# Attention row sums folded on GpSimd instead of accumulated by ScalarE

### What is the reference?

```python
h = _L0_tok_ref(x, emb_weight, proj_weight, scale)
h = h + _L0_attn_ref(_layernorm(h), mask, W_qk, W_v, W_out, b_out, conv)
h = h + _L0_ffn_ref(_layernorm(h), w_gate, w_up, w_down)
...
dots = jnp.einsum('bhid,bhjd->bhij', q, k) * SCALE
bias = conv[:, dist]
attn = jax.nn.softmax(dots + bias[None], axis=-1)
out = jnp.einsum('bhij,bhjd->bhid', attn, v)
```

### Which lines change?

ScalarE's exponentials lose their accumulated output. GpSimd adds the upper half of each row of 128 exponentials to the lower, three times (64, 32, 16 columns left), for all 8 heads at once; VectorE sums the last 16 columns and inverts as before. On GpSimd the folds stand behind the gathers of the slot, and in slot 0 ahead of the residual with the output bias. `sums` has one buffer, `fold` two.

```diff
--- before.py
+++ after.py
@@ -404,7 +404,8 @@
         lg = sb("lg", [P, 2, H, P], F32)
         row_max = sb("row_max", [P, 2, H], F32)
         pT = sb("pT", [P, 2, H, P], F32)
-        sums = sb("sums", [P, 2, H], F32)
+        fold = sb("fold", [P, 2, H, P // 2], F32)
+        sums = sb("sums", [P, H], F32)
         inv_sum = sb("inv_sum", [P, H], F32)
         inv_wide = sb("inv_wide", [P, 2, H * DV], F32)
         inv_T = sb("inv_T", [P, DT * P], F32)
@@ -436,6 +437,8 @@
         mixed = sem("mixed")
         inverted = sem("inverted")
         widened = sem("widened")
+        folded = sem("folded")
+        summed = sem("summed")
         inv_copied = sem("inv_copied")
         o_normed = sem("o_normed")
         projected = sem("projected")
@@ -739,8 +742,7 @@
                     b = (s + 1) % 2
                     act.wait_ge(maxed, n)
                     for q in range(H):
-                        last = act.activation(lg[:, b, q, :], lg[:, b, q, :], ACT.Exp, bias=row_max[:, b, q:q + 1],
-                                              accum_out=sums[:, b, q:q + 1])
+                        last = act.activation(lg[:, b, q, :], lg[:, b, q, :], ACT.Exp, bias=row_max[:, b, q:q + 1])
                     last.then_inc(exped, 1)
                 if is_seq(n - 2):
                     act.wait_ge(mixed, n - 1)
@@ -824,12 +826,23 @@
                 pool.wait_ge(rstd2_step, G * 2 + 1)
                 pool.tensor_tensor(t["rstd"][:, bass.ts(G, GS)], var2[:, :], a["minus_half"][:, :], ALU.pow).then_inc(rstd2_step, 1)
 
+            def fold_probs(n, b):
+
+                pool.wait_ge(exped, n)
+                wait(pool, summed, n - 2)
+                half, quarter, eighth = P // 2, P // 4, P // 8
+                pool.tensor_tensor(fold[:, b, :, :], lg[:, b, :, 0:half], lg[:, b, :, half:P], ALU.add).then_inc(folded, 1)
+                pool.wait_ge(folded, 3 * n - 2)
+                pool.tensor_tensor(fold[:, b, :, 0:quarter], fold[:, b, :, 0:quarter], fold[:, b, :, quarter:half],
+                                   ALU.add).then_inc(folded, 1)
+                pool.wait_ge(folded, 3 * n - 1)
+                pool.tensor_tensor(fold[:, b, :, 0:eighth], fold[:, b, :, 0:eighth], fold[:, b, :, eighth:quarter],
+                                   ALU.add).then_inc(folded, 1)
+
             def slot(g, s, par):
                 n = g * GS + s
                 if s == 0 and is_seq(n + GS):
                     rstd_of_h(g + 1)
-                if s == 0 and is_seq(n + GS):
-                    add_bias(g + 1)
                 if is_seq(n + 3 * GS):
 
                     if s == 1:
@@ -840,6 +853,10 @@
                         gather(1 - par, s)
                 if s == 3 and is_seq(n - 4):
                     rstd_of_h2(g - 1)
+                if is_seq(n - 1):
+                    fold_probs(n, (s + 1) % 2)
+                if s == 0 and is_seq(n + GS):
+                    add_bias(g + 1)
 
             def front0():
                 rstd_of_h(0)
@@ -907,6 +924,7 @@
                     dve.wait_ge(scores, n + 1)
 
                     wait(dve, p_turned, n - 1)
+                    wait(dve, folded, 3 * n - 5)
                     dve.tensor_tensor(lg[:, b, :, :].rearrange("p (u q) j -> p u (q j)", u=2), ps_s[:, :, :],
                                       a["bias"][:, :, :, :].rearrange("p u q j -> p u (q j)"), ALU.add).then_inc(biased, 1)
                 if is_seq(n - 3):
@@ -929,9 +947,11 @@
                 if is_seq(n - 3):
                     dve.wait_ge(stats2, n - 2)
                 if is_seq(n - 1):
-                    dve.wait_ge(exped, n)
+                    dve.wait_ge(folded, 3 * n)
+                    dve.tensor_reduce(sums[:, :], fold[:, 1 - b, :, 0:P // 8], AX_X, ALU.add).then_inc(summed, 1)
+                    dve.wait_ge(summed, n)
                     dve.reciprocal(inv_sum[:, :].rearrange("p (a u) -> p a u", u=2),
-                                   sums[:, 1 - b, :].rearrange("p (u a) -> p a u", u=2)).then_inc(inverted, 1)
+                                   sums[:, :].rearrange("p (u a) -> p a u", u=2)).then_inc(inverted, 1)
                     dve.wait_ge(inverted, n)
                     dve.tensor_copy(inv_wide[:, 1 - b, :].rearrange("p (h d) -> p h d", d=DV),
                                     inv_sum[:, :].unsqueeze(2).to_broadcast([P, H, DV])).then_inc(widened, 1)
```

### What does the profiler show before the change?

How to read it: one execution, slowest core, us unless ns; L and a number is a source line. 1 busy time by engine, 2 the same in 40 slices (tenths; PEclk the granted TensorE clock), 3 DMA queues, 4 the chain that set the end, 5 groups by cost and what they waited for, 6 DMA issues and landing times.

```text
span 1040.7 us, 18380 instructions
## 1 busy us (share of the span) xinstructions
PE 867.2 (83%) x5732; PEld 510.9 (49%) x5732; DVE 837.9 (81%) x1282; ACT 722.9 (69%) x1579; POOL 201.8 (19%) x221
## 2 busy tenths in 40 slices
PE   4477777777777777773999999999979999499998
PEld 4344444444444444442344444444424444288887
DVE  4767888888888888875477768899988999978885
ACT  1368888888888888882233338888879999634332
POOL 4433333333333331100000002333310000000000
PEclk9989999999999999996899999999989999799999
DMA  7000000000000000000476778888856666747762
GB/s 231 9 6 26 26 27 25 25 25 25 25 25 25 25 26 22 21 21 27 139 256 218 249 251 281 265 283 278 286 170 191 195 200 199 278 160 238 248 216 76
DMA packets 62117, 138.43 MB, mean 133 GB/s; under 512 B 22208, under 2 KB 33792, under 8 KB 61952
## 3 DMA queue, kind: packets, MB, share of 16 engines
q1 hardware_dynamic: 59600, 135.64, 38.3%
q0 software_dynamic: 2048, 2.10, 1.0%
q10 hardware_dynamic: 432, 0.22, 0.1%
HBM read 65.59 MB, written 68.16 MB: 129 GB/s over the span
## 4 chain that ended last, share of the span: by engine, by line
PE 32%; DMA 7%; ACT 4%; DVE 4%; issue 3%; POOL 2%; SPq 1%; DVEq 0%; POOLq 0%; ACTq 0%
PE ps_c L1617 19%; PE ps_c L1263 12%; DMA work<-gate_scratch 6%; POOL work L1357 2%; ACT work L1316 1%; ACT work L1319 1%; DVE big L1395 1%; ACT wgate_hl L1322 1%; DMA work<-level_scratch 1%; SPq L1176 1%; DVE big L1420 0%; DVE xq_hl L1464 0%; DMA work<-work 0%; DMA level_scratch<-work 0%; DVE wgate_hl L1402 0%
## 5 line engine op out<-in xcount | busy, mean ns | idle before, releaser
L1617 PE MATMUL ps_c<-xq_hl,wup_hl 128*128 (+1 forms) x1152 | 255.4, 382 | 11.8 <-DVE amax L1390 6.0
L742 ACT ACTIVATE lg<-lg,row_max 128x128 f32<-128x128 f32 x512 | 197.4, 390 | 0.1
L1617 PEld LDWEIGHTS ps_c<-xq_hl,wup_hl 128*128 128x128 f16 x1152 | 111.6, 98 | 154.6 <-DVE amax L1390 11.9
L1263 PE MATMUL ps_c<-wdown_hl,work 128*128 128x256 f16 x1152 | 127.5, 274 | 7.5 <-DVE work L1471 7.5
L613 PE MATMUL ps_probs<-ident,lg 128*128 128x128 f32 x512 | 71.9, 285 | 73.2 <-ACT lg L742 73.1
L1617 PE MATMUL ps_c<-xq_hl,wgate_hl 128*128 (+1 forms) x576 | 127.0, 384 | 7.0 <-DVE xq_hl L1375 7.0
L1263 PEld LDWEIGHTS ps_c<-wdown_hl,work 128*128 128x128 f16 x1152 | 113.4, 98 | 21.6 <-issue 7.8
L1285 ACT COPY big<-ps_c 128x1536 f32<-128x1536 f32 x32 | 46.1, 1440 | 100.3 <-PE ps_c L1617 97.9
L1329 ACT CAST work<-xq_hl 128x1536 f16<-128x1536 int16 x32 | 47.1, 1472 | 81.8 <-DVE xq_hl L1464 81.8
L613 PEld LDWEIGHTS ps_probs<-ident,lg 128*128 128x128 f32 x512 | 56.4, 143 | 91.8 <-ACT lg L742 91.8
L742 ACT ACTIVATION_READ_ACCUMULATOR lg<-lg,row_max 128x1 f32 x512 | 97.3, 190 | 0.0
(11 more groups left out here) (189 smaller groups left out, 1472.8 us busy)
## 6 DMA issues: line engine op xcount, KB each, us to landing
gate_scratch<-big SPq DMA_DIRECT2D x32, 768.0 KB, 3.3
work<-gate_scratch SPq DMA_DIRECT2D x32, 768.0 KB, 4.5
level_scratch<-work SPq DMA_DIRECT2D x32, 384.0 KB, 2.5
work<-level_scratch SPq DMA_DIRECT2D x32, 384.0 KB, 3.4
qu_scratch<-work SPq DMA_DIRECT2D x32, 384.0 KB, 2.6
xq_hl<-qu_scratch SPq DMA_DIRECT2D x16, 768.0 KB, 5.6
h_scratch<-big SPq DMA_DIRECT2D x16, 512.0 KB, 2.6
xq_hl<-h_scratch SPq DMA_DIRECT2D x16, 512.0 KB, 6.4
```

The lines of the kernel that those rows point to most:

```text
L742: last = act.activation(lg[:, b, q, :], lg[:, b, q, :], ACT.Exp, bias=row_max[:, b, q:q + 1], accum_out=sums[:, b, q:q + 1])
L1263: last = pe.matmul(ps_c[b % 2][:, s // 2, s % 2 * DM:(s % 2 + 1) * DM], o_hl[:, b % 2, xh, k * GT + s * P:k * GT + (s + 1) * P], t["wdown" ...
L1617: last = pe.matmul(ps[:, f, :], w[:, wh, k, cols], xq[:, xh, k, tok], start=i == 0, stop=i == len(terms) - 1)
```

### What were the times without the change?

| what | us |
|---|---|
| median of 3 runs | 1040.15 |
| the profiled execution: its own time | 1042.52 |
| its span | 1040.7 |
| busy in the window 250 to 350 us: TensorE, VectorE, ScalarE, GpSimd | 78.28, 83.77, 89.17, 35.02 |
| VectorE reciprocal of slot 3, and the same one group later, starts | 265.53, 291.65 |
| VectorE waits for ScalarE's inv_T copy, 150 to 440 us | 33.7 in 45 waits |
| slot 1's last exponential ends, transposes on TensorE start | 275.2, 275.37 |
| GpSimd busy over the span | 201.8 (19%) |

### Faster or slower?

The edit cost 4.1% of the run time.

The changed kernel takes 1083.09 us (median, 1080.85 to 1083.35) against 1039.93 us of the kernel before: a ratio of 1.041, 95% interval 1.040 to 1.043. That is 43 us slower. The forecast was 1055 us.

The account below looks back on a forecast made before the run. VectorE, stalled by GpSimd's queue, was to bound attention at 27.6 us a group, 1.5 more than before: thirteen gathering groups +19 us, the last three -4, sum +15, so 1055 us, range 1028 to 1080.

Parts of the forecast that it names:

- ScalarE's saving: ScalarE's exponentials without the accumulator read: 0.8 to 1.0 us less a slot, some 3.6 us a group.
- The folds' durations: GpSimd's three additions a slot: estimated at 1.28 + 0.74 + 0.47 us, with waits 2.75 us.
- The way to a faster kernel that was named: Folds well under estimate or overlapping the gathers' issue, slot 1 stall about 1 us: 1027 us; faster had chance 0.20.
- The 3.3 us stall between slots 0 and 1: From slot 3's aggregate to slot 1's reciprocal: GpSimd's queue takes 13.3 us, VectorE needs 10.0, so VectorE idles 3.3.
- In slots 2 and 3 this hides.: GpSimd's folds in slots 2 and 3, 2.75 us with waits, were to cost VectorE no stall.
- VectorE's floor: VectorE bounds a group at 23.1 us, plus 0.3 us a slot for the new sum and its wait: 24.3 us.
- the 27.6 us forecast: A gathering attention group: 13.3 us of GpSimd's queue plus 14.3 us for the rest, 1.5 us more than before.
- the 13 groups that gather: Attention groups with gathers: thirteen, together 19 us slower.
- The last three groups: End of attention, without gathers: no stall, a gain of about 1.2 us each, together -4 us.
- Contention would push upward: Contention between GpSimd and VectorE would raise the time above the forecast; no size given.

### Why the forecast had the direction and missed the size

**The main cause.** Attention runs in groups of four slots, one sequence in each. The change gives GpSimd three additions a slot, the folds, and the folds put GpSimd into VectorE's path in two ways at once. GpSimd's 1024-column residual addition, pushed behind the first fold of a group, ran beside the cast and subtraction with which VectorE splits the embeddings x, and held one of them for 2.3 to 2.45 us where it takes 0.29 to 0.43; and the work queued behind it (row numbers, two gathers, the next fold) then let VectorE wait 1.33 us for the second fold. Together they are 3.4 of the 5.7 us by which a group is longer than in the kernel without sums. Moving only the residual into slot 1 took the kernel from 1083.1 to 1060.3 us; moving the gathers behind the fold as well gave 1049.9. Without any row sums, and without the accumulated output, it took 996.65 in a single execution.

**The account, us a group of four slots.** It starts from the kernel without sums. The terms below the first are read in the changed kernel's trace:

| term | us |
|---|---|
| kernel without sums | 23.35 |
| VectorE's sum over 16 columns, 4 * 0.32 | 1.28 |
| a longer gap in front of the bias addition, where the change adds one wait (0.10, 0.11 and 0.11 us in slots 1 to 3, 0.04 in slot 0) | 0.36 |
| VectorE's split held by the residual, 2.45 - 0.42 | 2.03 |
| waits for the fold: slot 1 1.32; slot 2 0.97 in every other group | 1.80 |
| sum; measured | 28.82; 29.04 |

In the kernels with moved orders the hold of the split is replaced by that of the copy behind slot 1's inverse. With the residual in slot 1: 23.35 + 1.28 + 0.36 + 1.50 (copy held) + 1.44 (wait) = 27.93, measured 27.83. With the gathers moved too: 23.35 + 1.28 + 0.36 + 1.25 + 1.09 = 27.33, measured 27.21.

**ScalarE's saving: right, a little under the forecast.** The forecast had 0.8 to 1.0 us a slot; it is 0.73 (eight exponentials in 2.34 us in place of 3.07). The group that VectorE then bounds takes 23.35 us where 23.1 was forecast.

**The folds' durations: right.** 1.28 + 0.74 + 0.47 us was estimated, 1.28 + 0.73 + 0.46 measured. The way to a faster kernel that was named, folds well under the estimate, was thereby closed.

**The 3.3 us stall between slots 0 and 1: the right sum, and more than half of it for another reason.** It was worked out as the length of GpSimd's queue (13.3 us) less VectorE's own work (10.0). Measured are 2.03 held and 1.33 waited, 3.36 together. With the residual left out and powers of the same length in its place, which held no split instruction, the wait in slot 1 was 2.90 us and the time the same (1084.9 us), so in these slots the queue's length would have cost nearly as much without the hold. The agreement to 0.1 us is still partly luck: the hold was not in the sum, and it lengthens the queue too, since the copy of row numbers waits another 0.54 to 0.87 us for the held split.

**The step that failed: "In slots 2 and 3 this hides."** The forecast priced slots 2 and 3 at nothing. In slot 2 VectorE waits 0.97 us for the fold in every other group. The inverse of slot 0 is late by the hold, TensorE's mix waits for it (3.56 us before the one in slot 1), ScalarE waits for the mix (3.40 us), and its exponentials and with them the fold come late for slot 2. What tells the groups with the wait from those without is TensorE's granted clock. Here are two neighbouring groups of the changed kernel, in which GpSimd and VectorE run alike to within 0.02 us from slot 0's inverse on (237.93 and 267.31) until slot 2's fold:

```profile
240.53 1.91 PE L616 MATMUL ps_probs<-ident,lg 128*128 128x128 f32 x8
245.13 2.45 ACT L745 ACTIVATE lg<-lg,row_max 128x128 f32<-128x128 f32 x8
250.38 0.28 DVE L951 TENSOR_REDUCE sums<-fold 128x8 f32<-128x128 f32 x1 [0.97 <-POOL fold L839]
...
269.91 1.54 PE L616 MATMUL ps_probs<-ident,lg 128*128 128x128 f32 x8
273.49 2.45 ACT L745 ACTIVATE lg<-lg,row_max 128x128 f32<-128x128 f32 x8
278.74 0.29 DVE L951 TENSOR_REDUCE sums<-fold 128x8 f32<-128x128 f32 x1
```

In the first, TensorE, idle for 3.67 us before, has a granted clock of 0.50 of full speed (its lower level, 1.2 GHz) for the whole 2.5 us from 240.43 on, and the exponentials start 7.20 us after the inverse. In the second, idle for 3.56 us before, the clock of the same stretch is 0.78, so it rose within it, and they start after 6.18 us. All ten groups from 150 to 420 us follow this: five at 0.50 with the wait, five at 0.70 to 0.78 without. With the residual moved into slot 1 TensorE idled 1.5 to 1.7 us there, the clock was 1.00, and the wait was gone. With the gathers moved as well the clock was 1.00 too; the 1.09 us that VectorE waits in slot 2 there come from the two gathers queued in front of that fold. With the accumulated output kept beside the folds, the clock was 0.50 and the wait stood in every group, and the kernel took 18.5 us more; there ScalarE's own work is longer too. The forecast followed the delay on VectorE and GpSimd alone, and had neither TensorE's wait nor its clock.

**VectorE's floor was set too low.** This term is the larger one. 24.3 us a group was taken for VectorE with the new sum; it is 23.35 + 1.28 + 0.36 = 25.0, 0.7 us more. The longer gap in front of the bias addition was not counted. The edit adds one wait there and nothing else, but no run took that wait out alone, so this cause is argued and not shown. With slot 2's 0.5 us and 0.2 us that the account leaves open, this is the 1.4 us by which a group came out above the 27.6 us forecast. In the profiled executions the part up to slot 51, which is the 13 groups that gather, grew by 35.6 us where 19 were forecast.

**The last three groups: wrong sign.** They were to gain 1.2 us each, since nothing is gathered. But the residual is still there in two of them. In the timeline of VectorE, in the first:

```profile
437.13 2.45 DVE L910 TENSOR_TENSOR x_hl<-x_dup,x_hl 128x256 f16<-128x256 f32 x1
439.51 1.35 DVE L877 TENSOR_SCALAR e_hl<-emb_rows 128x256 f16<-128x256 f32 x1
440.89 0.90 DVE L879 SCALAR_TENSOR_TENSOR e_hl<-emb_rows,e_hl 128x256 f16<-128x256 f32 x1
```

The fold of slot 1 starts there 0.04 us after the residual ends and holds two more instructions. The slots from 52 on took 84.2 us in place of 78.5, 5.8 more where 4 less were forecast. "Contention would push upward" stood in the forecast as a remark, without a price; looking for VectorE instructions under the addition's new place would have given it one.

### What carries over to other kernels?

An idle engine is not a free one: before giving GpSimd work, list what stands behind the new work in its queue, where each piece will now run, and which VectorE instructions run at that time. Here that list would have shown a 2.4 us addition landing on a cast of 0.29 us. A busy share that grows without more instructions is a hold; compare the longest and the usual duration of one instruction. And when the result of the moved work feeds an engine that others wait for in order, follow the delay once round all of them, not only to the engine that waits first. Read the granted clock behind a long idle stretch as well: here the delay came back to VectorE in those groups in which the clock stayed low.

### What did the hardware show?

GpSimd's additions, the residual's 1024 columns and the fold's 512 and 256, held VectorE's cast, copy and tensor_scalar, and its tensor_tensor and scalar_tensor_tensor with both inputs in SBUF, until they had ended: 0.28 to 0.43 us alone, 0.8 to 2.46 us when held. Additions with one input in PSUM (1.23 and 0.41 us) and row maxima (1.21 us), which also ran beside folds, did not change. The Trainium skill, page "SBUF — State Buffer", section "Who interferes with whom", says that VectorE and GpSimd share a pair of ports as an exclusive lock, that whoever issues first has it for the whole instruction, and that a VectorE instruction with at most one SBUF input outside the 2-port modes does not contend. This trace agrees: a held instruction ends 0.14 to 0.28 us after the addition, wherever in it it began, and the additions with an input in PSUM were not held. The other way round the addition took 2.79 us in place of 2.40 where VectorE's x_dup had started 0.36 us ahead of it. Two powers of 4 columns, each over 1 us long, held neither the cast nor the subtraction that ran beside them (0.44 and 0.42 us).

The accumulated output costs about 0.09 us an exponential of 128 columns on ScalarE (0.384 us from start to start with it, 0.29 without), though its read is charged 0.19 us. The Trainium skill, page "ScalarE: Activation LUTs", section "What ACT_TABLE_LOAD costs", gives 280 ns + 0.833 ns a column less an overlap of 93 ns with the bias as a pointer, which is an estimate of 0.294 us from its figures and agrees with the 0.29.

TensorE's granted clock is 0.90 to 0.93 of full speed in mid-attention of the changed kernel, and 1.00 before and in the kernel with both orders moved. It is 0.50 (1.2 GHz) behind TensorE's longest idle stretch of a group: 3.56 to 3.79 us in the changed kernel, 4.5 to 4.6 us with only the folds moved, 2.60 us with the residual in slot 1. Behind the idle stretches of 1.5 to 1.7 us of that last kernel it is 1.00. Eight transposes that take 1.09 us at full clock took 1.91 at 0.50, and 1.54 where the clock rose meanwhile. In the changed kernel this goes with 0.97 us of waiting on VectorE in every other group, and a group with the wait is 0.7 us longer than one without (29.38 against 28.68, from slot 0's inverse to the next), some 5 us over seven such groups, an estimate from these rows.
